# Scan stage of a four-stage block: the fourth product with C of each unit on GpSimd instead of VectorE

### What does this kernel compute?

```python
def step(state, inp):
    d, b, c, u = inp
    dA = jnp.exp(d[..., None] * A)
    state = state * dA + (d * u)[..., None] * b[:, None, :]
    y = jnp.einsum('bdn,bn->bd', state, c)
    return (state, y)
...
y = y + D[None, :, None] * x
y = y * silu(z)          # z is the layernorm of the rows
```

### What was edited?

The fourth state's product moves from VectorE's second call, which becomes one state wide, to a new GpSimd call at the end of each unit's turn; TensorE waits for it ahead of the last four transposes, and the load of the next C waits for it too.

```diff
+        pool_prod = sem("pool_prod")
...
                     sp.wait_ge(prod_ready, 2 * (UNITS * (b - 1) + GROUPS * (DC - 1) + q + 1))
+                    sp.wait_ge(pool_prod, UNITS * (b - 1) + GROUPS * (DC - 1) + q + 1)
...
+            def last_product(g):
+                b, l = divmod(g, UNITS)
+                r = st[:, g % STBUF, NG - 1, :]
+                pool.wait_ge(c_in[l % GROUPS], 16 * b + 16)
+                pool.wait_ge(scanned, NG * g + NG)
+                nc.gpsimd.tensor_tensor(r, r, Cb[:, l % GROUPS, NG - 1, :], ALU.mult).then_inc(pool_prod, 1)
+
...
                 if l in (4, 5) and b > 0:
                     for t in range(HT):
                         z_by_tanh(b - 1, (l - 4) * HT + t)
+                last_product(g)
...
                 for n in range(part * HN, (part + 1) * HN):
+                    if n == NG - 1:
+                        pe.wait_ge(pool_prod, g + 1)
                     for t in range(TT):
...
             def products(g, part):
                 b, l = divmod(g, UNITS)
-                own = slice(part * HN, (part + 1) * HN)
+                own = slice(part * HN, HN + part)
                 r = st[:, g % STBUF, own, :]
                 dve.wait_ge(c_in[l % GROUPS], 16 * b + 16)
-                dve.wait_ge(scanned, NG * g + HN * (part + 1))
+                dve.wait_ge(scanned, NG * g + HN + part)
                 nc.vector.tensor_tensor(r, r, Cb[:, l % GROUPS, own, :], ALU.mult).then_inc(prod_ready, 1)
```

### What does the profiler show before the change?

How to read it: one execution, slowest core, us unless ns; L and a number is a source line. 1 busy time by engine, 2 the same in 40 slices (tenths; PEclk the granted TensorE clock), 3 DMA queues, 4 the chain that set the end, 5 groups by cost and what they waited for, 6 DMA issues and landing times. The chain is left out here.

```text
span 2242.4 us, 25327 instructions
## 1 busy us (share of the span) xinstructions
PE 1372.2 (61%) x8632; PEld 1186.8 (53%) x8640; DVE 1674.9 (75%) x2144; ACT 881.7 (39%) x1489; POOL 851.9 (38%) x502
## 2 busy tenths in 40 slices
PE   1330302034343279789789789354899999999930
PEld 0110100023332179679689689343788889998830
DVE  7999999766756499999999999363456665557864
ACT  2433413023232244444444444142455566665510
POOL 4446564000000354564554554137750000006876
PEclk7655655555656589899799799776899999999975
DMA  4646466315530635726627534046997866668877
GB/s 164 252 167 233 154 232 241 122 37 198 216 146 37 233 113 208 264 90 228 237 97 252 206 122 171 22 172 245 375 344 237 283 202 212 204 203 309 299 220 227
DMA packets 164830, 446.78 MB, mean 199 GB/s; under 512 B 16464, under 2 KB 18512, under 8 KB 154976
## 3 DMA queue, kind: packets, MB, share of 16 engines
q1 hardware_dynamic: 118944, 324.15, 41.1%
q0 software_dynamic: 22928, 82.33, 10.4%
q10 hardware_dynamic: 22832, 38.69, 4.7%
HBM read 263.71 MB, written 181.40 MB: 198 GB/s over the span
## 5 line engine op out<-in xcount | busy, mean ns | idle before, releaser
L884 POOL TENSOR_TENSOR mix_st<-mix_Bb,mix_du 128x2048 f32<-128x2048 f32 x64 | 293.3, 4583 | 279.6 <-DVE mix_st L1169 266.1
L1161 DVE TENSOR_TENSOR_SCAN mix_st<-mix_dA,mix_st 128x512 f32<-128x512 f32 x256 | 312.0, 1219 | 39.7 <-POOL mix_st L884 19.8
L1570 POOL DMA_INDIRECT moe_gat<-x_by_expert,moe_where x128 | 159.1, 1243 | 403.0 <-DMA x_by_expert<-moe_ys 364.3
L1034 ACT ACTIVATE mix_dA<-mix_dt,mix_A 128x512 f32<-128x512 f32 x256 | 177.1, 692 | 287.7 <-DVE mix_st L1161 282.8
L955 PE MATMUL mix_G<-mix_xThi,mix_wup 128*128 128x256 f32 x1408 | 279.1, 292 | 15.5 <-issue 15.5
L955 PEld LDWEIGHTS mix_G<-mix_xThi,mix_wup 128*128 128x128 f32 x1408 | 232.6, 198 | 18.2 <-issue 16.8
L1694 PE MATMUL moe_G<-moe_xhi,moe_whi 128*128 128x288 f32 x768 | 233.4, 304 | 0.0
L1694 PE MATMUL moe_G<-moe_xlo,moe_whi 128*128 128x288 f32 x768 | 227.7, 296 | 0.0
L1694 PE MATMUL moe_G<-moe_xhi,moe_wlo 128*128 128x288 f32 x768 | 227.6, 296 | 0.0
L981 PE MATMUL mix_Y<-mix_ident,mix_st 128*128 128x128 f32 x1024 | 149.1, 295 | 90.6 <-DVE mix_st L1169 90.6
L955 PE MATMUL mix_G<-mix_xTlo,mix_wup 128*128 128x256 f32 x704 | 203.4, 289 | 0.0
(11 more groups left out here) (248 smaller groups left out, 3396.3 us busy)
## 6 DMA issues: line engine op xcount, KB each, us to landing
mix_wup<-w_halves SPq DMA_DIRECT2D x44, 1024.0 KB, 5.6
x_by_expert<-look_zeros SPq DMA_DIRECT2D x10, 4096.0 KB, 15.3
moe_raw<-in_ew SPq DMA_DIRECT2D x32, 1280.0 KB, 6.4
moe_xt<-x_by_expert SPq DMA_DIRECT2D x128, 256.0 KB, 5.2
x_by_expert<-moe_ys ACTq DMA_DIRECT2D x128, 256.0 KB, 4.8
x_by_expert<-quant_zeros SPq DMA_DIRECT2D x6, 4096.0 KB, 19.5
mix_wdn<-w_halves SPq DMA_DIRECT2D x44, 512.0 KB, 6.6
mix_Bb<-bc_rows SPq DMA_DIRECT2D x16, 1024.0 KB, 9.1
```

Source lines behind the costliest of these rows:

```text
L884: nc.gpsimd.tensor_tensor(st[:, g % STBUF, :, :], Bb[:, q, :, :], du[:, k % 2, :].unsqueeze(1).to_broadcast([P, NG, S]), ALU.mult).then_in ...
L1034: nc.scalar.activation(dA[:, :], dt[:, k % 2, :], ACT.Exp, scale=A[:, c, m:m + 1]).then_inc(da_ready, 1)
L1161: nc.vector.tensor_tensor_scan(r, dA[:, :], r, 0.0, ALU.mult, ALU.add).then_inc(scanned, 1)
L1570: pool.indirect_dma_start(out=gat[:, q, :], out_offset=None, in_=s["XG"], in_offset=bass.IndirectOffsetOnAxis(ap=where[:, i, k:k + 1], axi ...
```

### How long did it take before?

| what | us |
|---|---|
| time, median of 3 (2243.45 to 2244.85) | 2243.93 |
| profiled execution: its time, its span | 2243.9, 2242.4 |
| 760 to 1450 us (the scan stage): TensorE, VectorE, ScalarE, GpSimd busy | 559.38, 605.32, 293.18, 341.85 of 690 |
| 1000 to 1060 us (late slots of a batch): TensorE, VectorE, GpSimd busy | 60.00, 56.76, 27.62 of 60 |
| 1060 to 1120 us (into the next batch): TensorE, VectorE, GpSimd busy | 43.71, 55.26, 33.28 of 60 |

### Faster or slower?

Change in run time: +0.32%.

| | before | with the change |
|---|---|---|
| time, median (lowest to highest) | 2244.11 us (2239.69 to 2250.59, 16 runs) | 2252.02 us (2246.94 to 2258.20, 15 runs) |
| profiled execution: its time, its span | 2243.9, 2242.4 | 2250.64, 2249.1 |

The ratio is 1.0032, with a 95% interval of 1.0022 to 1.0043: the change costs about 7 us. In the two traces the whole of it lies in the scan stage: from the start of its first scan to that of its last it took 1407.03 - 766.27 = 640.76 us before and 1414.75 - 766.44 = 648.31 us after, 7.55 us more.

The account below looks back on a forecast made before the run. VectorE was taken to lead in slots 0 to 7 of the scan stage, TensorE in the later slots. 2243.9 + 13 (rstd delay) - 1 (rest of the saving) gave 2256 us, range 2246 to 2263 us.

Parts of the forecast that it names:

- the term for the normalisation: Slots 0 and 1: rstd comes 3.3 to 4.0 us later, costing 3.1 to 3.7 us a batch, 12 to 15 in four.
- the rest of the sum: Scan stage apart from the rstd delay: 1 us gained, what is left of a saving of at most 20 us.
- The rstd chain: Slot 0's new product delays slot 1's rstd, normalise, decay and scan; loss 3.1 to 3.7 us a batch.
- The rest of the saving: Slots 0 to 7: of at most 20 us, about nothing (1 us) stays, as the engines' products disturb each other.
- The late slots: Later slots of a batch: TensorE is busy throughout, so time freed on VectorE brings nothing.
- TensorE's wait: Transposes: rival named after the traces, not in the forecast; TensorE's wait for the moved product costs; no chance given.

### Why was the prediction right in its time and wrong in its split?

The forecast was 2256 us in a range of 2246 to 2263, slower by over 0.2%. Measured were 2252.02 us and a ratio of 1.0032 (1.0022 to 1.0043), so the direction and the range held. The shares did not, and that the total came so near is in part luck: the term for the normalisation was too large by 6 us or more, and the rest of the sum, set at a gain of 1 us, was a loss of some 1 to 4 us.

- **The main cause** is that GpSimd's product and VectorE's operations on two SBUF tensors ran one after the other. The change saved VectorE 21.3 us of products and lengthened the low halves (subtractions of two SBUF tensors for the feed-forward, which it does not touch) from 32.9 to 71.2 us in all: 35 of the 88 took about 1.5 us instead of 0.4, with a GpSimd product in their way for 1.1 us. Slots 8 to 10 of the second batch (a batch has 16 slots) went from 9.14 to 9.70 us each. With the rstd operations moved back in time, the kernel whose GpSimd product was cut to one column took 0.9950 of the time before, and that with the whole product 1.0017: the product's long reads cost 0.0067, about 15 us, more than the 11 us that could be saved. The same long product added to the kernel before, with nothing but the loads of C waiting for it, cost 0.0148, 33 us. Writes of about the same length in its place cost 0.0016.

- **The Trainium skill** states this in "SBUF — State Buffer", section "Who interferes with whom": a VectorE instruction with two SBUF inputs contends with a GpSimd instruction that reads SBUF, not with one that only writes. The traces agree on both halves: a pair of low halves took 1.83 us beside the product and 0.74 beside the memsets.

- **The rstd chain** is the term of the sum that was mis-sized. Four small GpSimd operations make rstd, the factor of a normalisation; they now stand behind the new product, and the next scan waits for what follows from them. The mechanism was right, and 3.1 to 3.7 us a batch were forecast for it, 12 to 15 us in all. Making rstd ahead of slot 0's product brought the ratio from 1.0032 to 1.0017, which is 3.4 us by the ratios and 6.5 us in the traces of the scan stage. The term was too large for two reasons. The four operations were taken at their old 3.7 us and took 934.65 - 932.32 = 2.3 us in the changed kernel: before, the first and the last had run beside VectorE's products. And the loss was expected to stay because VectorE leads. With GpSimd only writing in the product's place, which delays rstd and little else, slots 0 and 1 were 4.93 us longer over the four batches, but slot 6, where VectorE had waited for TensorE, was 3.34 us shorter and the whole stage only 1.84 us longer.

- **The rest of the saving** in slots 0 to 7 was put at about nothing (1 us), since the two engines disturb each other: a VectorE product had taken 2.08 us beside two GpSimd products for the gate. That was nearly the right size. With rstd moved back in time, slots 0 to 7 were 0.25 us longer than before in all four batches together. It hides two parts that the prediction did not weigh: slots 2 to 5 and 7 were 5.3 us longer, and slots 0, 1 and 6 were 5.0 us shorter, 3.7 of them in slot 6.

- **The late slots** of a batch were put at nothing because TensorE is full there. That freed time brings nothing there is so: with GpSimd's product cut to one column, slots 8 to 15 of the second batch took 78.36 us against 78.03 before. But VectorE still led in slots 8 to 10, at 9.14 us against the 10.15 us at which TensorE holds slot 14, and time added to it cost: they grew by 0.55 us each in the second batch, and over the four batches slots 8 to 15 hold 2.01 us of the stage's 7.55.

- **TensorE's wait** for the moved product, a plausible rival, is hardly in it: 0.5 us of its 93.6 us of idle time before the transposes, and 3.3 of 108.2 before their weight loads.

- **Starting the product after VectorE's own** freed the low halves (405 ns) but not the time: alone it gave 1.0044, with rstd moved as well 1.0005. GpSimd's 1.29 us and the 4.62 us of its next inputs then ran into the next two-state product, which took 2.09 us in a late slot, and rstd of the second normalisation came late, so that slot 3 took 11.45 us instead of 9.91. Whether a third placement avoids both was not tried.

The stage lengths of the traces, one execution each, and the ratios do not agree to the microsecond: 7.55 us against 0.0032 x 2244 = 7.2 for the change, 8.6 against 11 for the cut product, 9.6 against 15 for the cost of the long one. The split between the two causes is known to some 5 us.

### What carries over to other kernels?

Before work is moved from VectorE to GpSimd, list the VectorE instructions that read two SBUF tensors beside the place where it will run: in these traces each of them and a reading GpSimd instruction took turns, so that where they met the moved work was paid for on VectorE at about GpSimd's length. A pair of low halves lost 1.83 - 0.74 = 1.09 us; a unit's products gained 0.54 us (34.5 us over 64 units with GpSimd's product cut to one column). VectorE's scans and the hidden values, with one operand in PSUM, went undisturbed (1.22 us and 0.40 us before and after). A stretch in which freed time brings nothing can still lose by added time, as slots 8 to 10 did here. And see what stands behind the new instruction in its engine's queue: the small operations of a normalisation, 2.3 us of work, held the next slot's scans.

### What did the runs show of the hardware that was not expected?

- Small GpSimd operations suffer as well: the last of the four 128x4 operations took 1.06 us beside a VectorE product in the kernel before, ending within 0.1 us of it, and 0.20 with the change, without one beside it:

```profile
928.74 1.22 DVE L1169 TENSOR_TENSOR mix_st<-mix_st,mix_Cb 128x1024 f32<-128x1024 f32 x1
928.96 1.06 POOL L893 TENSOR_TENSOR mix_nmr<-mix_zero,mix_nmr 128x4 f32<-128x4 f32 x1
```

- In the rows looked at, the one that came second waited. In slot 1 of the changed kernel, with no low half, VectorE's one-state product came first and took 0.66 us, and GpSimd's took 1.57:

```profile
941.58 0.66 DVE L1181 TENSOR_TENSOR mix_st<-mix_st,mix_Cb 128x512 f32<-128x512 f32 x1
...
941.80 1.57 POOL L895 TENSOR_TENSOR mix_st<-mix_st,mix_Cb 128x512 f32<-128x512 f32 x1 [2.36 <-DVE mix_st L1173]
```

  At the end of slot 0, behind a low half of 0.40 us, GpSimd's product took 1.30 us, and VectorE's one-state product behind the low half 1.76.
- A VectorE scan, whose decay lies in PSUM, took 1.22 us (mean 1218 to 1219 ns) beside GpSimd's 4.58 us products and without them.
